# Gate scores of a routed FFN taken from un-normalised rows in fp32 products, with the norm put on the scores

## What was changed

The rows x themselves, without mean and norm, are turned as soon as they are summed (`turn_rows`), copied whole to SBUF as fp32 (`xf`; the last tile half by ScalarE, half by VectorE), and multiplied with the fp32 gate weights, four products a tile (`gate`). Four more fp32 products with ones give the column sums of the gate weights. On the scores VectorE then makes `score * r - (sum * mean * r - bias)`, where r is the reciprocal of the deviation. The normalised rows are still made for the sort, but the last tile's is written behind the choice. The store of x to DRAM waits for the sum and no longer for `xn`. The fp16 gate weights and their cuts are gone.

```diff
...
@@ -187,7 +188,7 @@
         top = sb("top", [P, T], F32)
         first = sb("first", [P, T], F32)
 
-        lg, cand, onehot = [at(160 + i, T * EXPERTS, F32).rearrange("p (t e) -> p t e", t=T) for i in range(3)]
+        lg, cand, offset = [at(160 + i, T * EXPERTS, F32).rearrange("p (t e) -> p t e", t=T) for i in range(3)]
         choice_b = at(148, T * EXPERTS, BF16).rearrange("p (t e) -> p t e", t=T)
         below = at(149, T * (EXPERTS + 1), BF16).rearrange("p (t e) -> p t e", t=T)
         place = at(150, T, F32)
...
@@ -424,7 +431,7 @@
                 load_item(2 * m + 1, 1)
 
             for t in range(T):
-                sp.wait_ge(xn_ready, 2 * T + t + 1)
+                sp.wait_ge(x_summed, t + 1)
                 sp.dma_start(x_rows[t * P:(t + 1) * P, :], x_res[:, t, :]).then_inc(x_stored, 16)
 
 
@@ -500,8 +507,6 @@
             for t in range(T):
                 pool.wait_ge(xn_hi_cut, t + 1)
                 if t == 2:
-                    pool.wait_ge(xn_ready, 3 * T)
-                if t == 3:
                     pool.wait_ge(chosen, 1)
                 nc.gpsimd.tensor_tensor(xn_lo[:, t, :], xn[:, t, :], xn_hi[:, t, :], ALU.subtract).then_inc(
                     xn_lo_cut, 1)
@@ -615,7 +620,6 @@
                 k_tail(1, i, i % 2)
 
             act.wait_ge(const_in, 48)
-            nc.scalar.activation(gate_hi[:], small[:, 24:56], ACT.Copy, scale=W_SCALE).then_inc(cst_ready, 1)
 
             def v_step(half, i, par):
                 act.wait_ge(v_proj, 8 * half + i + 1)
@@ -803,14 +807,17 @@
                 act.wait_ge(xn_ready, 2 * T + t + 1)
                 nc.scalar.activation(xn_hi[:, t, :], xn[:, t, :], ACT.Copy).then_inc(xn_hi_cut, 1)
 
-            layer_norm_std(3, 0, 1)
-            layer_norm_std(3, 1, 2)
+            def turned_rows(t):
+                act.wait_ge(xf_turned, t + 1)
+                part = C if t < T - 1 else C // 2
+                nc.scalar.activation(xf[:, 0:part, t * P:(t + 1) * P], chunks(bank[TURN_BANKS[3][t]][:])[:, 0:part, :],
+                                     ACT.Copy).then_inc(xf_copied, 1)
+
             for t in range(T):
-                if t in (1, 3):
-                    layer_norm_std(3, (t + 3) // 2, (t + 5) // 2)
-                turned_x(3, [t])
-                if t < 3:
-                    xn_hi_part(t)
+                turned_rows(t)
+                layer_norm_std(3, t, t + 1)
+                if t:
+                    xn_hi_part(t - 1)
             xn_hi_part(3)
 
 
@@ -1102,17 +1109,14 @@
 
             def residual(stage, done, banks, scale):
 
-                lag = 1 if stage == 2 else 2
+                lag = 1
                 for t in range(T + lag):
-                    early = stage == 3 and t == T - 1
-                    if early:
-                        turned_x(stage, [t - lag])
                     if t < T:
                         dve.wait_ge(done, t + 1)
                         then(nc.vector.scalar_tensor_tensor(x_res[:, t, :], banks[t][:], scale, x_res[:, t, :],
                                                             ALU.mult, ALU.add))
                         layer_norm_stats(t)
-                    if t >= lag and not early:
+                    if t >= lag:
                         turned_x(stage, [t - lag])
                     if stage == 2 and t == T:
 
@@ -1228,15 +1232,24 @@
                 o_cut(2 * m + 1, 1)
             e_cut(EXPERTS - 2, ITEMS - 2, 0)
             e_cut(EXPERTS - 1, ITEMS - 1, 1)
-            dve.wait_ge(cst_ready, 2)
-            then(nc.vector.scalar_tensor_tensor(gate_lo[:], small[:, 24:56], W_SCALE, gate_hi[:], ALU.mult,
-                                                ALU.subtract))
-
+            nc.vector.memset(ones_f, 1.0).then_inc(ones_f_set, 1)
             dve.wait_ge(sort_loaded, 16)
             nc.vector.tensor_copy(before, sort_c[:, SC_BEFORE:SC_BEFORE + P])
             nc.vector.tensor_copy(iota_h, sort_c[:, SC_IOTA:SC_IOTA + 512])
-            residual(3, o_out, bank[0:4], 1.0 / (W_SCALE * O_SCALE))
-
+            for t in range(T):
+                dve.wait_ge(o_out, t + 1)
+                nc.vector.scalar_tensor_tensor(x_res[:, t, :], bank[t][:], 1.0 / (W_SCALE * O_SCALE), x_res[:, t, :],
+                                               ALU.mult, ALU.add).then_inc(x_summed, 1)
+                dve.wait_ge(x_summed, t + 1)
+                layer_norm_stats(t)
+                if t:
+                    layer_norm_out(3, t - 1)
+            last = T - 1
+            dve.wait_ge(xf_turned, T)
+            nc.vector.tensor_copy(xf[:, C // 2:C, last * P:T * P],
+                                  chunks(bank[TURN_BANKS[3][0]][:])[:, C // 2:C, :]).then_inc(xf_half, 1)
+            dve.wait_ge(ln_std, 1 + 3 * T)
+            then(nc.vector.reciprocal(ln_r[:, last:T], ln_sd[:, last:T]))
 
             def over(a, shape):
                 return a.broadcast_to(shape)
@@ -1244,9 +1257,16 @@
             gate_bias, index = small[:, 8:16], small[:, 16:24]
             iota = sort_c[:, SC_IOTA:SC_IOTA + 512]
             te = [P, T, EXPERTS]
+
+            then(nc.vector.tensor_tensor(mean_r, ln_mv[:, :, 0], ln_r[:], ALU.mult))
+            dve.wait_ge(gate_sums, 1)
+            sums = bank[1][:, 256:256 + EXPERTS]
+            then(nc.vector.tensor_tensor(offset[:], over(sums.unsqueeze(1), te), over(mean_r.unsqueeze(2), te), ALU.mult))
+            then(nc.vector.tensor_tensor(offset[:], over(gate_bias.unsqueeze(1), te), offset[:], ALU.subtract))
             dve.wait_ge(logits, T)
-            then(nc.vector.scalar_tensor_tensor(lg[:], bank[0][:, 0:T * EXPERTS].rearrange("p (t e) -> p t e", t=T),
-                                                1.0 / W_SCALE, over(gate_bias.unsqueeze(1), te), ALU.mult, ALU.add))
+            then(nc.vector.tensor_tensor(lg[:], bank[0][:, 0:T * EXPERTS].rearrange("p (t e) -> p t e", t=T),
+                                         over(ln_r[:].unsqueeze(2), te), ALU.mult))
+            then(nc.vector.tensor_tensor(lg[:], lg[:], offset[:], ALU.add))
             then(nc.vector.tensor_reduce(top[:], lg[:], AX.X, ALU.max))
 
             then(nc.vector.tensor_tensor(cand[:], lg[:], over(top[:].unsqueeze(2), te), ALU.is_lt))
@@ -1258,6 +1278,8 @@
             nc.vector.tensor_tensor(choice_b, over(index.unsqueeze(1), te), chosen_of, ALU.is_equal)
             nc.vector.tensor_tensor(below, over(iota[:, 0:EXPERTS + 1].unsqueeze(1), [P, T, EXPERTS + 1]),
                                     over(first[:].unsqueeze(2), [P, T, EXPERTS + 1]), ALU.is_gt).then_inc(chosen, 1)
+            nc.vector.tensor_scalar(xn[:, last, :], x_res[:, last, :], ln_mv[:, last, 0:1], ln_r[:, last:T],
+                                    ALU.subtract, ALU.mult).then_inc(xn_ready, 1)
             nc.vector.tensor_copy(names[:, :, 0], sort_c[:, SC_PLACE:SC_PLACE + T])
             nc.vector.tensor_copy(names[:, :, 1], first[:]).then_inc(named, 1)
 
@@ -1587,6 +1609,14 @@
                 for u in range(8):
                     attend(g, g % 2, u)
 
+            def turn_rows(t):
+                pe.wait_ge(x_summed, t + 1)
+                for c in range(C):
+
+                    where = bank[TURN_BANKS[3][0 if t == T - 1 and c >= C // 2 else t]]
+                    mm = nc.tensor.transpose(where[:, c * P:(c + 1) * P], x_res[:, t, c * P:(c + 1) * P], ident[:])
+                mm.then_inc(xf_turned, 1)
+
             def o_step(kv, par, start=False, stop=False, tiles=range(T)):
                 pe.wait_ge(o_lo, 4 * kv + 4)
                 pe.wait_ge(cut_lo, C * (WO + 1 if isinstance(kv, int) and kv == 0 else 2 * kv + 14))
@@ -1599,9 +1629,9 @@
                                       (w_hi[:, h * D:(h + 1) * D], w_lo[:, h * D:(h + 1) * D])))
                     if stop and t == T - 1:
 
-                        turn_x(3, [0])
+                        turn_rows(0)
                         three(bank[t][:], pairs[:2], start=start, stop=False)
-                        turn_x(3, [1])
+                        turn_rows(1)
                         mm = three(bank[t][:], pairs[2:], start=False, stop=True)
                     else:
                         mm = three(bank[t][:], pairs, start=start, stop=stop)
@@ -1635,22 +1665,29 @@
                     nc.tensor.matmul(bank[2][:, 0:P], ones_b[:], ones_b[:], start=True, stop=True,
                                      skip_group_check=True)
 
-            for t in range(T):
-                if t == 1:
-                    keep_warm(32)
-                if t in (0, 1):
-                    turn_x(3, [t + 2])
-                if t == T - 1:
-                    keep_warm(10)
-                pe.wait_ge(xT_cut_lo, 2 * T + t + 1)
-                tok = slice(t * P, (t + 1) * P)
-                three(bank[0][:, t * EXPERTS:(t + 1) * EXPERTS],
-                      [((xT_hi[:, c, tok], xT_lo[:, c, tok]),
-                        (gate_hi[:, c * EXPERTS:(c + 1) * EXPERTS], gate_lo[:, c * EXPERTS:(c + 1) * EXPERTS]))
```

(38 more changed lines are left out.)

## The computation

```python
def _layernorm(x, axis=-1, eps=1e-05):
    m = jnp.mean(x, axis=axis, keepdims=True)
    v = jnp.var(x, axis=axis, keepdims=True)
    return (x - m) / jnp.sqrt(v + eps)

x = x + attention(_layernorm(x))          # ends in out @ o_proj_w.T
xf = _layernorm(x).reshape(-1, 512)       # 512 tokens
gate_logits = xf @ gate_w.T + gate_b      # 8 scores for each token
selected = jnp.argmax(softmax(gate_logits), axis=-1)
for j in range(8):
    yj = xf @ expert_w[j].T + expert_b[j]
    out = out + jnp.where((selected == j)[:, None], yj, 0.0)
x = x + out
```

## The kernel as it stood

| what | value |
|---|---|
| time, median of 3 runs | 613.6 us (613.47 to 614.64) |
| the profiled execution's own time | 614.98 us |
| its span in the profile | 613.2 us |
| TensorE busy | 591.0 us, 96% of the span |
| VectorE busy | 452.7 us, 74% |
| ScalarE busy | 399.4 us, 65% |
| GpSimd busy | 277.2 us, 45% |

### Profiler output for the unedited kernel

One profiled execution on the slowest core, in us unless ns is written; L12 is line 12 of the kernel. 1 busy time (PEld: TensorE's weight loads), 2 busy tenths in 40 slices (PEclk: granted clock), 3 DMA queues, 4 the chain that ended last, 5 costly groups with the idle time before them and its releaser, 6 DMA issues.

```text
span 613.2 us, 10541 instructions
## 1 busy us (share of the span) xinstructions
PE 591.0 (96%) x3056; PEld 287.3 (47%) x3056; DVE 452.7 (74%) x1075; ACT 399.4 (65%) x1107; POOL 277.2 (45%) x218
## 2 busy tenths in 40 slices
PE   9999999999999999999799999989999999999996
PEld 7545444444444444443254545435444444446542
DVE  4899885566668788787799999889998454647522
ACT  4869245554556487877999999989998244544100
POOL 0390013344340065555888878878887000002442
PEclk9999999999999999999999999999999999999999
DMA  7931102433431088877899999999999776441311
GB/s 249 425 122 69 69 1 86 162 140 137 160 121 69 1 189 210 203 197 146 156 189 187 190 184 187 184 209 188 181 191 178 193 246 247 167 196 65 89 56 68
DMA packets 180558, 96.70 MB, mean 158 GB/s; under 512 B 170528, under 2 KB 170656, under 8 KB 176672
## 3 DMA queue, kind: packets, MB, share of 16 engines
q1 hardware_dynamic: 178976, 91.95, 61.5%
q0 software_dynamic: 960, 3.15, 1.6%
q10 hardware_dynamic: 576, 1.05, 0.5%
HBM read 52.08 MB, written 2.10 MB: 88 GB/s over the span
## 4 chain that ended last, share of the span: by engine, by line
PE 61%; DVE 16%; ACT 10%; DMA 5%; issue 5%; POOL 2%; SPq 1%; DVEq 0%; ACTq 0%
PE bank L1332 55%; ACT arena L763 3%; DMA arena<-in_ffn_scale 3%; DMA arena<-arena 2%; ACT arena L758 2%; PE bank L1561 2%; PE bank L1363 2%; PE bank L1676 1%; ACT bank L557 1%; DVE arena L1082 1%; DVE arena L1021 1%; DVE ln_st L839 1%; DVE arena L867 1%; DVE arena L1078 1%; DVE arena L835 1%
## 5 line engine op out<-in xcount | busy, mean ns | idle before, releaser
L1332 PE MATMUL bank<-arena 128*128 128x512 f16 (+1 forms) x2436 | 539.6, 379 | 12.3 <-DMA arena<-arena 3.9
L1332 PEld LDWEIGHTS bank<-arena 128*128 128x128 f16 (+1 forms) x2436 | 235.6, 98 | 294.3 <-issue 13.3
L493 POOL TENSOR_TENSOR arena<-arena 128x512 f16<-128x512 f32 x128 | 150.0, 1172 | 32.7 <-ACT arena L758 26.8
L1182 DVE CUSTOM_DVE_ANT_0 arena<-bank,arena 128x512 f32<-128x512 f32 x128 | 87.9, 687 | 15.0 <-PE bank L1332 10.0
L763 ACT ACTIVATE arena<-arena,lift 128x512 f32<-128x512 f32 x128 | 91.4, 714 | 5.1 <-DVE lift L1185 3.9
L835 DVE SCALAR_TENSOR_TENSOR arena<-arena 128x512 f16<-128x512 f32 (+1 forms) x100 | 70.1, 752 | 29.1 <-ACT arena L537 29.0
L758 ACT ACTIVATE arena<-arena 128x512 f16<-128x512 f32 x128 | 78.7, 615 | 0.5 <-DMA arena<-arena 0.5
L537 ACT ACTIVATE arena<-arena 128x512 f16<-128x512 f32 (+1 forms) x100 | 55.8, 616 | 33.9 <-PE bank L1332 19.1
L483 POOL TENSOR_TENSOR arena<-arena 128x512 f16<-128x512 f32 x32 | 45.0, 1407 | 63.1 <-DVE arena L1101 63.1
L557 ACT ACTIVATE bank<-bank 128x128 f32<-128x128 f32 x192 | 50.5, 263 | 23.6 <-PE bank L1332 18.2
L463 POOL TENSOR_TENSOR arena<-arena 128x1024 f32<-128x1024 f32 x11 | 25.9, 2354 | 46.5 <-ACT arena L637 46.5
(11 more groups left out here) (151 smaller groups left out, 491.4 us busy)
## 6 DMA issues: line engine op xcount, KB each, us to landing
arena<-in_stream SPq DMA_DIRECT2D x28, 1024.0 KB, 5.0
arena<-in_ffn_scale SPq DMA_DIRECT2D x11, 768.0 KB, 4.8
arena<-in_ffn_int SPq DMA_DIRECT2D x11, 512.0 KB, 3.3
arena<-arena SPq DMA_TRANSPOSE x160, 3.4
arena<-in_nat SPq DMA_DIRECT2D x2, 1024.0 KB, 10.0
arena<-in_stream ACTq DMA_DIRECT2D x4, 256.0 KB, 6.0
arena<-in_stream SPq DMA_DIRECT2D x4, 256.0 KB, 6.0
arena<-in_x SPq DMA_DIRECT2D x1, 1024.0 KB, 8.9
```

The costliest lines, as they stand in the source:

```text
L493: nc.gpsimd.tensor_tensor(p_nat[u][:, S2:2 * S2], xn[:, (u + 2) % 4, :], p_nat[u][:, 0:S2], ALU.subtract).then_inc(p_lo, 1)
L1182: nc.vector.tensor_tensor_reduce(xn[:, (u + 2) % 4, :], bank[u % 4][:], mask[:, u % 2, :], -1.0, BIG, ALU.add, ALU.min, nmax[:, u % 4, 0:1 ...
L1332: mm = nc.tensor.matmul(out_ap, w, m, start=start and n == 0, stop=stop and n == 3 * len(pairs) - 1, skip_group_check=True)
```

## A guess before measuring

The prediction took a dependent chain behind the last output product, not a throughput, as the bound. TensorE and VectorE work left 0.9 us of about 2 us possible gain: 612.7 us, 8 in 10 between 611.9 and 614.4.

## On the chip

The edit cost 0.68% of the run time.

The changed kernel takes 617.79 us (median of 10 runs, 615.14 to 620.55) beside 613.87 us for the kernel before in the same session: ratio 1.0068, 95% interval 1.0052 to 1.0084. It is slower by 0.7%.

What follows compares the result with a forecast made beforehand.

Steps and rivals of the forecast that it cites:

- the price of an fp32 product: TensorE's score products and column sums: one product costs one to two fp32 weight loads, a group of four 0.4 to 0.9 us, 0.55 likeliest.
- The last turn can follow the sum: Behind the last output product: turn no longer waits for statistics; scores about 2 us earlier if TensorE free, otherwise turn near 565.2.
- The gain of up to 1.4 us: Best score ahead of the choice: VectorE's remaining work limits how much sooner it can come to 1.4 us.
- bound of 567.2 us for the best score: VectorE's statistics, third row's norm, half copy and some five small operations keep the best score from coming before about 567.2.
- Behind the choice I charge nothing: Between choice and sort: last row's norm, its high part and the low parts have about 2 us, so no cost.
- the end does move with the choice: At the kernel's end: experts hold TensorE 25.91 us, so whatever moves the choice moves the end by the same amount.
- the strongest way to slower: TensorE ahead of the choice: groups cost 1.0 us, five in series set the scores, best score 1.3 us late; 614.9 us.

## Afterwards

### Why the prediction was wrong

**Main cause.** The change puts five groups of four fp32 products on TensorE, in its fixed order, ahead of the choice of the expert. In the changed kernel's profile they take 0.79 + 2.61 + 1.51 + 1.61 = 6.52 us of the 14.05 us from the end of the last output product to the first sort product; that stretch took 8.88 us before. With each fp32 product made one fp16 product, so that the low parts of the scores are left out, and nothing else changed, the stretch fell from 14.05 to 9.95 us: 4.10 of the 5.17 us lost, and all but 0.14 of the 4.24 us that were lost ahead of the choice. In time the loss against the kernel before fell from 3.92 to 1.83 us (617.79 beside 613.87 us, then 615.23 beside 613.4 us). The same exchange in a kernel that loads the square root's table early and holds the clock at 1.00 with fillers took the stretch from 11.93 to 9.34 us and the loss in time from 3.69 to 0.09 us. So the fp32 products cost the time at the full clock too; the half clock at which most of them ran in the changed kernel is part of their price there.

**The step that failed: the price of an fp32 product.** The prediction read it from the four weight loads of an fp32 turn, 0.42 us, and took each product as one to two such loads: 0.4 to 0.9 us a group of four, 0.55 likeliest, 2.75 us for five. In the changed kernel the five took 6.52 us. With the clock held at 1.00 by fillers a group took 0.79 to 0.86 us, the upper end, and the five 4.1 us; each fp32 product is recorded as two loads and two products. So 1.4 us of the 3.8 us too little are there at full clock, and 2.4 us came with the half clock. By an estimate from the prediction's own sum, the full-clock price alone would have given 612.7 + 1.4 = 614.1 us; the way from there to 617.79 us needs more than that price. The twelve fp16 products that such a group replaces had taken 0.47 us. An estimate by the Trainium skill's page FP8 and Floating Point Precision, section TensorE Precision Notes, which has a true fp32 product as four passes through the array, would be about 0.44 us, four times the 0.11 us from the start of one fp16 group to that of the next (563.97 to 564.08 in the changed kernel with fp16 products). The trace's 0.79 us is dearer than that.

**What the prediction left out: the clock.** It charged every product at the rate of the rows of before, in which the granted clock was 1.00. The change also took away most of the 42 fillers among the score products, and among the eight-column products the clock fell from 1.00 to 0.50, from 2.4 to 1.2 GHz. At the half clock the last two groups took 1.51 and 1.61 us and the last turn 0.95 us, where the one ahead of the fall took 0.66. The kernel before with those fillers left out lost its clock too, at a cost of 1.08 us in the stretch and none that its time shows (ratio 1.0009, interval 0.9994 to 1.0023). Fillers put back among the fp32 products held the clock at 1.00, but the kernel still took 618.58 us: the fillers lay on the same path. So 2.4 us of the five groups' 6.52 us go with the half clock, but the clock's share of the loss in time stays open; no run held the clock without adding work.

**"The last turn can follow the sum": it followed the score products.** The prediction had the last turn start near 565.2, 2.3 us behind the last output product. In the changed kernel it started in the chain at 565.58, 4.70 us behind it, when TensorE had done the column sums and two tiles' scores; the sum that it needs had been done at 563.65. That sum was late as well. It was expected where it was before, 0.17 us behind the last output product (563.06 to 562.89), and began 2.09 us behind it, since ScalarE now copies the first turned tile ahead of its first square root, and the 1.28 us load of the square root's table follows that copy; VectorE waited 3.62 us for the deviation. In the kernel before, the same load ran at 551.88, in a pause of ScalarE. A square root run early, and nothing else, shortened the stretch from 14.05 to 12.62 us; the time was 616.29 beside 617.79 us, with ratios to the kernel before whose intervals overlap (1.0019 to 1.0061 and 1.0052 to 1.0084).

**The gain of up to 1.4 us was not there.** With fp16 products, fillers that held the clock, an early table load and GpSimd's last low parts made later, the stretch was 8.41 us, 0.47 us shorter than before, and the time 613.46 us, ratio 0.9992 (0.9979 to 1.0006): no difference that can be measured. The prediction's bound of 567.2 us for the best score had left out that VectorE's own work on the earlier rows delays the last sum: in that run it began 1.47 us behind the last output product.

**"Behind the choice I charge nothing": 0.93 us.** The prediction held that the work moved behind the choice would fit into the time before the sort. From the end of the choice to the first sort product the kernel before took 1.95 us, the changed one 2.88 us. Two things took 0.64 us of it side by side: the count waited for 24 fillers that ran at the half clock until 572.88, though the choice had ended at 572.05, and was done at 573.67; and VectorE's two small copies were done at 573.62, as the first of them, of 128x4 numbers, took 1.13 us. The other 0.29 us lie between the start of the permutation and the first sort product; its four tiles took 1.43 us instead of 1.14. With the clock held, fp16 products and the table loaded early, the count was done in time, and the slow copy and the slower permutation kept the 2.88 us; making GpSimd's low fp16 parts of the last two tiles, which had started at the choice, later brought it to 1.95 us, the copy to 0.17 us and the whole stretch from 9.34 to 8.41 us.

**What held.** The experts and the sort take 41.4 us behind the first sort product in both kernels, so the end does move with the choice. And the strongest way to slower that was named, fp32 products in series that set the scores, is what happened; it was priced at 614.9 us with a group at 1.0 us, too low for want of the half clock (1.51 and 1.61 us a group), the late table load and the 0.93 us behind the choice.

### What to carry to other kernels

Before a chain of cut-and-multiply steps is replaced by fp32 products, price one group of them at the width in question: here four products of eight columns cost 0.79 us in fp32 and 0.11 us in fp16, and what the shorter chain saved was less than the five groups cost. Where fillers go out together with other work, read the granted clock of the stretch first; and look whether the fillers that stay lie on the path, as the 24 ahead of the count did here once the clock had fallen. And an instruction that is moved ahead of another can move an automatic table load with it, and can meet another engine's work that the old order kept apart.

### What the hardware showed that was not expected

- The clock fell in a stretch in which TensorE was recorded busy for 1.00 of every microsecond: with the square root's table loaded early, from 559 on, and the clock fell in the microsecond from 564 (0.60, then 0.50). It had run fp32 products of eight columns and one turn since its last output product; with products of 128 columns put among them it stayed at 1.00. The Trainium skill's page TensorE: Matmul & The Clock Gate, Part 1, has two states for one core's clock, 1.2 and 2.4 GHz; the traces agree, with 0.50 and 1.00 and mixed values only in a microsecond of change.
- A VectorE copy of 128x4 numbers took 1.13 us beside GpSimd's low parts and 0.17 us without them. The Trainium skill's page SBUF — State Buffer, section Who interferes with whom, says that copies and casts on VectorE can need a port that GpSimd also uses, and that the later one waits until the earlier is done. The traces agree: in the changed kernel GpSimd's first low part behind the choice began at 572.19 and took 1.33 us, to 573.52, and the copy that had begun at 572.42 ended at 573.55.
- The same VectorE normalisation of a 128x512 tile took 0.55 us as a rule, and 1.35 us where it began 0.09 us behind one of GpSimd's low parts, in the kernel with fp16 products, fillers and the early table load.
